# Moving the fourth expert of a mixture beside the first score maxima, and a copy of values on ScalarE

## What was changed

The eight pieces of the fourth expert, with the outputs of the third, leave the place behind the first layer's feed-forward and join those of the fifth and sixth between the 22 steps of maxima: 24 pieces over steps 0 to 21, where 16 stood over steps 1 to 19. The fourth expert's hidden products now use the one pair of banks of the fifth and sixth. In `rest`, ScalarE copies the third pair of the first group's values right behind the first unit's exponentials for the sums, ahead of that unit's weights, instead of at the start of the second unit. The order of the pieces among themselves, and TensorE's order in `rest`, stay.

```diff
-MAX_FROM, MAX_TO = 4, 6
+MAX_FROM, MAX_TO = 3, 6
...
-        "ffn": output(1) + hidden(2, 0) + hidden(2, 1) + both(3),
+        "ffn": output(1) + hidden(2, 0) + hidden(2, 1),
     }
-    pieces = both(4) + both(5)
+    pieces = both(3) + both(4) + both(5)
     for k, piece in enumerate(pieces):
-        places.setdefault(("max", 1 + k * (AHEAD[0] - 2) // len(pieces)), []).append(piece)
+        places.setdefault(("max", k * AHEAD[0] // len(pieces)), []).append(piece)
...
                     pieces = pieces_at(u)
-                    for key in pieces[:1]:
-                        take(key)
+                    if u != 1:
+                        for key in pieces[:1]:
+                            take(key)
                     sums(u)
+                    if u == 0:
+                        take(pieces_at(1)[0])
                     for key in pieces[1:2]:
                         take(key)
                     weights(u, 0)
```

## What the kernel has to compute

```python
xn = layernorm(x)
x = x + L0_attn(xn) + L0_ffn(xn)        # 16 heads of 8, causal softmax; gated SiLU, 384 wide
xn = layernorm(x)
x = x + L1_attn(xn) + L1_ffn(xn)

# L1_attn: hierarchical attention, 16 heads of 64, blocks of 16
qkv = xn @ w_qkv.T                       # then means of pairs of q and k, sums of pairs of v, 4 levels
y, A = exp(S - max S) @ v, sum(exp(S - max S))   # for each level, in blocks of 16
out = (Ysum / (Asum + 1e-8)) @ w_out.T + b_out

# L1_ffn: causal attention in 64 columns (16 heads of 4), then 8 experts of which 2 are chosen
hid = silu(t @ w1[e]) * (t @ w3[e])      # t (512, 128), w1 and w3 (128, 256)
y_e = hid @ w2[e]                        # w2 (256, 128)
y = sum over e of gate[:, e] * y_e       # all 8 are computed, gate is zero for the others
```

## The kernel as it stood

| what | before |
|---|---|
| time, median of 3 runs | 958.05 us (958.01 to 961.53) |
| time of the profiled execution | 958.96 us |
| its span | 957.1 us |
| TensorE busy | 857.0 us (90%) |
| VectorE busy | 539.1 us (56%) |
| ScalarE busy | 462.6 us (48%) |
| GpSimd busy | 171.2 us (18%) |
| mean granted TensorE clock | 0.971 |

### Its profile

How to read it: one execution, slowest core, us unless ns; L and a number is a source line. 1 busy time by engine, 2 the same in 40 slices (tenths; PEclk the granted TensorE clock), 3 DMA queues, 4 the chain that set the end, 5 groups by cost and what they waited for, 6 DMA issues and landing times.

```text
span 957.1 us, 22298 instructions
## 1 busy us (share of the span) xinstructions
PE 857.0 (90%) x9090; PEld 534.5 (56%) x9208; DVE 539.1 (56%) x1373; ACT 462.6 (48%) x842; POOL 171.2 (18%) x327
## 2 busy tenths in 40 slices
PE   3389689899999999899998999999999999999797
PEld 1135366666555656657554556656555566666555
DVE  4382336674686445683777254765668354675344
ACT  1235167653326567653315657754324647755221
POOL 3000264101000245301100045401100026500100
PEclk9799599999999999999999999999999999999799
DMA  7500010000500021000410011000220002000000
GB/s 248 173 2 10 10 47 3 2 3 7 62 1 2 1 51 26 3 2 3 54 14 2 2 38 38 3 2 2 35 34 1 2 16 51 2 3 1 1 1 12
DMA packets 22741, 23.28 MB, mean 24 GB/s; under 512 B 5232, under 2 KB 21488, under 8 KB 22128
## 3 DMA queue, kind: packets, MB, share of 16 engines
q1 hardware_dynamic: 20192, 19.42, 9.2%
q10 hardware_dynamic: 2448, 2.43, 0.9%
HBM read 9.26 MB, written 1.05 MB: 11 GB/s over the span
## 4 chain that ended last, share of the span: by engine, by line
PE 75%; DVE 9%; ACT 5%; POOL 4%; issue 3%; DMA 1%; ACTq 1%; SPq 0%; DVEq 0%; POOLq 0%
PE psum L1655 11%; PE psum L1565 9%; PE psum L1550 7%; PE psum L1668 6%; PE psum L1531 6%; PE psum L1798 5%; PE psum L1865 4%; DVE maxima L1261 4%; PE psum L1534 3%; PE psum L1604 3%; PE psum L1553 3%; PE psum L1806 3%; PE psum L1832 2%; PE psum L1574 2%; PE psum L1595 2%
## 5 line engine op out<-in xcount | busy, mean ns | idle before, releaser
L1261 DVE TENSOR_REDUCE maxima<-psum 128x1 f32<-128x512 f32 (+3 forms) x352 | 213.3, 635 | 66.8 <-PE psum L1534 62.9
L922 ACT ACTIVATE probs<-psum 128x1024 f32<-128x1024 f32 (+3 forms) x256 | 170.7, 704 | 151.7 <-PE psum L1553 149.8
L1655 PE MATMUL psum<-hT,w_w 128*128 128x512 f32 x256 | 123.5, 606 | 1.3 <-DVE wide L1359 1.3
L1531 PE MATMUL psum<-ks,qs 128*128 128x256 bf16 (+3 forms) x457 | 106.0, 298 | 19.9 <-DMA ks<-parts 11.9
L1550 PE MATMUL psum<-qs,ks 128*128 128x256 bf16 (+3 forms) x497 | 105.9, 299 | 15.0 <-DVE maxima L1261 8.5
L1565 PE MATMUL psum<-probs,v_aug 128*12 128x512 f32 (+3 forms) x1024 | 93.1, 436 | 0.0
L1534 PE MATMUL psum<-hidden,ident_b 128*128 128x128 bf16 (+2 forms) x352 | 87.1, 248 | 5.3 <-issue 3.6
L1531 PEld LDWEIGHTS psum<-ks,qs 128*128 128x128 bf16 x512 | 43.7, 99 | 80.1 <-issue 34.5
L763 POOL TENSOR_TENSOR var_eps<-mv,w_eps 128x4 f32<-128x4 f32 x8 | 1.6, 202 | 442.0 <-DVE mv L1202 442.0
L1080 ACT ACTIVATE a_bd<-sT 32x256 f32<-32x256 f32 x192 | 78.8, 410 | 2.3
L1668 PEld LDWEIGHTS psum<-w_w,wide 128*128 128x128 f32 x512 | 64.2, 192 | 23.6 <-issue 19.4
(11 more groups left out here) (153 smaller groups left out, 1271.9 us busy)
## 6 DMA issues: line engine op xcount, KB each, us to landing
w_w<-in_w SPq DMA_DIRECT2D x3, 1024.0 KB, 8.7
qs<-parts SPq DMA_DIRECT2D x48, 64.0 KB
ks<-parts SPq DMA_DIRECT2D x36, 64.0 KB
w_qkv<-in_qkv SPq DMA_DIRECT2D x1, 1536.0 KB, 6.8
qs<-parts SPq DMA_DIRECT2D x48, 32.0 KB
ks<-parts SPq DMA_DIRECT2D x48, 32.0 KB
x_sb<-in_x SPq DMA_DIRECT2D x4, 256.0 KB, 3.5
qs<-m_hi SPq DMA_DIRECT2D x64, 2.0 KB
```

Of the source, the lines that this page charges most:

```text
L922: act.activation(probs[:, n % P_RING, :, 0:width], psum[:, k:k + R, 0:width], ACT.Exp, scale=(1.0 / HD0, 1.0 / HD1 ** 0.5)[a])\
L1261: dve.tensor_reduce(to, s, AX.X, ALU.max)\
L1531: pe.matmul(psum[:, k, n * width:(n + 1) * width], qs[:, C * r + c, t * P:(t + 1) * P], ks[:, c, 0:width], start=(n == 0), stop=True, skip ...
L1655: ins = pe.matmul(psum[:, k + i, :], w[("w1", "w3")[i]][:, e, fc * P:(fc + 1) * P], hT[:, :], start=True, stop=True)
```

## Expected

TensorE was taken to bound the kernel, waiting for another engine at the two changed places. 958 - 9 (wait and clock, 3 us in each of three batches) - 3 (ScalarE's copy) = 946, 947 with a little given back; range 940 to 955.

## Timing with the edit

Change in run time: +1.0%.

The changed kernel takes 968.18 us (median of 7 runs, 964.59 to 972.82) against 958.05 us before (955.59 to 961.53): a ratio of 1.0102, 95% interval 1.0071 to 1.0133. It is about 1% slower. The profiled execution took 964.59 us, the fastest of the seven, with a span of 962.7 us and a mean granted clock of 0.973; so the trace shows about 5.6 us of the 10 us.

A forecast was written before the change was run, and what follows sets the result against it.

The forecast's parts named there:

- The first step of the forecast: At the first maxima of three batches: they begin 5.2 us sooner once the fourth expert no longer stands ahead of them.
- The load of the stage: In the maxima stage: TensorE has 23.1 us of work, VectorE's end comes up to 2.7 us sooner; 1.8 us wait saved per batch.
- The clock: Behind TensorE's stop before the first attention scores: granted clock 0.57 over 4 us costs about 1.7 us; 1.2 us saved per batch.
- ScalarE's earlier copy: In the projections' waits for ScalarE's copies, 7.5 us in seven places: 0.7 us less in each of four batches, 3 us in all.
- The way named for a slower kernel: Expert's hidden products in one bank pair stop TensorE over 1 us at six turns, clock falling: about 966 us; slower 0.05.

## Afterwards

### Why the prediction was wrong

The forecast was 947 us, 940 to 955, most likely faster. The kernel took 968.18 us.

**The main cause.** The loss comes from a transfer to which the forecast gave no term. The first step of the forecast was that the maxima begin 5.2 us sooner when the fourth expert leaves its place ahead of them. They can't: they read the stacked queries and keys, and the 24 copies that stack them land 24.5 to 25.6 us after the first is issued. Before the change this landing came some 1.7 us (an estimate from the times of issue) ahead of the first maxima and showed as no wait. After it TensorE stands still for 3.8, 2.7 and 3.5 us in the three batches, 10.0 us in all, and the maxima begin only 1.5, 2.6 and 1.8 us sooner. With 12 of the 24 copies cut from 64 KB to 1 KB, which makes the scores wrong but leaves every instruction in place, the changed kernel took 956.93 us instead of 968.18, and the kernel before with the same cut stayed at 958.74 (ratio 1.0001). The expert had been filling the time in which the copies landed; moved behind the landing, its work came on top. The forecast counted no transfer at all, though the kernel's first step of maxima has a wait for this stack, and the kernel's trace before the change has the times of issue. The Trainium skill, page "DMA: Bandwidth & Descriptors", in its section on the anatomy of one DMA (there for the gpsimd path), says that a semaphore wait happens at the issuing sequencer and that the DMA engines just consume their queues. The trace agrees as far as it goes: SyncE issues the last copy at 250.51 us, and it has landed only at 261.09.

**The load of the stage.** The forecast gave TensorE 23.1 us of work in the 22 steps, 17.9 + 5.2, and VectorE's end as the bound, so that 1.8 us of stop would go in each batch. With the short copies, and so without the wait for the landing, the maxima begin 5.2 us sooner and the stop of 2.0 us for VectorE does go. But TensorE is busy 23.82 us in the 22 steps, against 17.40 before: the eight moved pieces add 6.4 us between the short products of the maxima, where they had taken 5.2 us in a block, 1.2 us more for the same work. Two waits for VectorE, 1.1 us for the single pair of banks and 0.2 us, come with them. So the stage grows by 5.9 us (25.38 against 19.47) for a start 5.2 us sooner: 0.7 us lost in each batch, where 1.8 us were forecast as gained, and 3 us with the clock. Even without the wait for the landing the change brings nothing measurable (0.9991, interval 0.9968 to 1.0014). Why the pieces take TensorE longer between the maxima than in a block is open.

**The clock.** The forecast took the granted clock of 0.57 after the stop of the first batch for a cost of each batch, and counted 1.2 us three times. The same stop in the second and third batch of the same trace is followed by a clock of 1.00:

```profile
506.25:510.25 4.00, 3.98 (x33) 2.29 (x37) 2.72 (x5) 3.09 (x4) 0.00 (x0) 1.00 0.00 0
728.74:732.74 4.00, 3.97 (x33) 2.28 (x37) 2.72 (x5) 3.09 (x4) 0.00 (x0) 1.00 0.00 0
```

These are windows of the kernel before. Only one of three attentions behind the stop is longer, 35.73 us against 34.37: in this trace the term was 1.4 us once, not 3.6 us in all. It is not the same batches each time: with ScalarE's earlier copy alone, and in the kernel before with the short copies, the same stop was followed by a lower clock in two batches of three. After the change a lower clock follows the waits for the stack, again not in every batch:

```profile
261.40:265.40 4.00, 4.00 (x14) 2.23 (x14) 1.12 (x2) 0.60 (x1) 0.00 (x0) 0.64 0.00 0
485.60:489.60 4.00, 4.00 (x24) 2.65 (x24) 2.22 (x4) 0.60 (x1) 0.00 (x0) 1.00 0.00 0
709.10:713.10 4.00, 4.00 (x11) 1.94 (x11) 0.69 (x1) 0.60 (x1) 0.00 (x0) 0.57 0.00 0
```

```profile
261.40:262.40 1.00, 1.00 (x4) 0.52 (x4) 0.69 (x1) 0.00 (x0) 0.00 (x0) 1.00 0.00 0
262.40:263.40 1.00, 1.00 (x3) 0.27 (x2) 0.00 (x0) 0.00 (x0) 0.00 (x0) 0.54 0.00 0
263.40:264.40 1.00, 1.00 (x6) 0.53 (x5) 0.00 (x0) 0.28 (x1) 0.00 (x0) 0.50 0.00 0
```

The Trainium skill, page "TensorE: Matmul & The Clock Gate", Part 1, lists two states of the clock gate, 1.2 GHz for idle and 2.4 GHz for busy, and calls the setting binary. The trace agrees: the granted clock of these windows is 1.00 or close to 0.50, and the four matmuls at 261.42 take 2.66 us, where four such take 1.98 us at full clock later in the stage.

**ScalarE's earlier copy.** The forecast was 3 us less. Its mechanism is seen: TensorE's waits for such copies fall from 7.5 to 1.3 us, and the four hierarchical stages lose 4.5 us in the trace after the change and 5.2 us with the copy alone. Some 1.4 us of that is a lower clock in the third of the four in the trace before the change, which two other kernels with the old place of the copy don't have; against those the copy alone brings 3.5 to 3.6 us in its trace, near the forecast. The time of the kernel doesn't follow by as much: with the copy alone it took 958.13 us, ratio 0.9991, interval 0.9972 to 1.001. Two stretches elsewhere in its one trace are 1.4 us longer each, both with a lower clock in a part of them; why the median of ten runs keeps so little of the gain stays open.

**The way named for a slower kernel.** It was that products in the single pair of banks stop TensorE by over 1 us at each of six turns, about 966 us. The measured time is near that by luck, for the mechanism was another: in the changed kernel's first stage TensorE waits for VectorE 0.2 us in all behind the landing, and without the wait for the landing 1.1 us once for those banks.

What is shown: the loss is the moved expert's (971.76 us with it alone), and the landing of the stack is its cause (10.6 us between the changed kernel with and without short copies, none in the control). What is only read from the traces: that the rest of the expected gain went into the 1.2 us that the moved pieces take TensorE longer and into the 1.3 us of new waits, in each batch.

### What to carry to other kernels

Work that stands ahead of a stage may be what hides a transfer that the stage needs. Before moving it, find every semaphore that the stage's first instruction waits for, and count when the last of its copies lands, not when it is issued; a wait that shows as zero may have a slack of 1 or 2 us (here an estimated 1.7). Look at all repetitions of a stage, and at a second trace where there is one, before a clock term is multiplied by their number. And where the change moves work and removes none, an engine that idles 2 us can give back 2 us at most: here 1.2 us of slower work and 1.3 us of new waits took more than that.

### What was not expected of the hardware

24 copies of 64 KB from on-chip memory to on-chip memory in one queue went at 1.07 us each, while one was issued every 0.65 us; from 244 to 258 us the 16 DMA engines were busy 0.57 of the time by the mean and moved 67 GB/s. From 260 to 261 us after the change no DMA engine moved anything, and TensorE was released only at 261.09: more than 1 us from the last bytes to the release. A stop of TensorE of 2.0 us was followed by a lower clock in one batch of three in one trace and in two of three in two others. A wait of 2.7 us was not followed by one, a wait of 2.8 us in another kernel's trace was, and so were those of 3.5 to 3.8 us each time. Behind the wait of 3.8 us TensorE ran the first microsecond at full clock, and only then at half.
